# Attention scores issued in pairs of head groups, alternating between two 32-row groups of TensorE

## The edit

`scores(g)` is called for g = 0 and 2 alone, and issues the matmuls of groups g and g + 1 alternately, one from each, into both banks. It waits once, for both banks: the count that group g + 1 waited for before. Each group's last matmul adds to `sc_mm` as before.

```diff
                     def scores(g):
+
                         if g == 0:
                             pe.wait_ge(sem(f"qk_c{l}"), i + 1)
-                        wait(pe, (f"exp{l}", "kept")[l], i * NG + g - 1)
-
-                        r = g * 2 * DK
+                        wait(pe, (f"exp{l}", "kept")[l], i * NG + g)
                         for m in range(KC):
-                            mm = pe.matmul(SC[g % 2][:, m * D:(m + 1) * D], qt[r:r + 2 * DK, m, :],
-                                           kt[r:r + 2 * DK, m, :, :], start=True, stop=True)
-                        mm.then_inc(sem(f"sc_mm{l}"), 1)
+                            for b in range(2):
+                                r = (g + b) * 2 * DK
+                                mm = pe.matmul(SC[b][:, m * D:(m + 1) * D], qt[r:r + 2 * DK, m, :],
+                                               kt[r:r + 2 * DK, m, :, :], start=True, stop=True)
+                                if m == KC - 1:
+                                    mm.then_inc(sem(f"sc_mm{l}"), 1)
...
-                        if on[0]:
+                        if on[0] and g % 2 == 0:
                             scores(g)
```

## What the kernel has to compute

```python
qh, kh, vh = (split_heads(qp), split_heads(kp), split_heads(vp))
scores = jnp.einsum('bhsd,bhtd->bhst', qh, kh) / jnp.sqrt(jnp.float32(D_K))
attn = jax.nn.softmax(scores, axis=-1)
ctx = jnp.einsum('bhst,bhtd->bhsd', attn, vh)
...
return ctx @ wo.T + bo
```

## Baseline

| | before |
|---|---|
| time, median of 3 runs | 1408.95 us (1405.14 to 1412.11) |
| span of the profiled execution | 1392.5 us |
| TensorE matmul busy | 1214.6 us (87%) |
| VectorE busy | 582.3 us (42%) |
| ScalarE busy | 584.0 us (42%) |
| score matmuls (line 966), instructions | 512, 374 ns median duration |

### Profiler output for the unedited kernel

The page is one execution under the profiler, slowest core; times in us unless marked ns, Lnnn a source line. Parts: engine busy times, 40 slices in busy tenths (PEclk is TensorE's granted clock), DMA queues, the critical chain, the costliest instruction groups (busy, mean ns, idle before and its releaser), DMA issues.

```text
span 1392.5 us, 23993 instructions
## 1 busy us (share of the span) xinstructions
PE 1214.6 (87%) x6196; PEld 946.7 (68%) x6197; DVE 582.3 (42%) x1920; ACT 584.0 (42%) x1584; POOL 427.7 (31%) x538
## 2 busy tenths in 40 slices
PE   4999999998379999995699999999929999999950
PEld 3777778775268888884578788788715676676730
DVE  1246776766512222221246666666651222222213
ACT  2445656652034444442577777777402111211100
POOL 1005555546500000002655776663330000000026
PEclk9689999997589999997799999999659999999975
DMA  6253333332544444443443344342110111011024
GB/s 214 93 163 113 117 113 120 115 111 74 169 136 155 154 151 153 155 153 118 126 136 119 106 143 136 113 128 88 50 61 30 34 34 34 30 34 34 31 63 140
DMA packets 100081, 147.80 MB, mean 106 GB/s; under 512 B 14016, under 2 KB 82624, under 8 KB 99648
## 3 DMA queue, kind: packets, MB, share of 16 engines
q1 hardware_dynamic: 81792, 102.65, 23.1%
q0 software_dynamic: 15360, 41.96, 9.4%
q10 hardware_dynamic: 2880, 2.62, 0.6%
HBM read 89.90 MB, written 57.28 MB: 106 GB/s over the span
## 4 chain that ended last, share of the span: by engine, by line
PE 76%; POOL 6%; ACT 5%; issue 5%; SPq 3%; DMA 3%; DVE 2%; POOLq 1%; DVEq 0%; ACTq 0%
PE ps L923 30%; PE ps L1143 9%; PE ps L966 8%; PE ps L917 7%; PE ps L954 6%; PE ps L1048 6%; PE ps L1105 4%; PE ps L974 4%; PE ps L1136 2%; POOL arena L400 2%; ACT arena L555 2%; POOL lists L387 2%; SPq L303 1%; ACT probs L474 1%; DMA lists<-rows,gpos 1%
## 5 line engine op out<-in xcount | busy, mean ns | idle before, releaser
L378 POOL TENSOR_TENSOR ypos<-yrow,zeros 128x8 uint32<-128x8 uint32 (+1 forms) x17 | 3.7, 216 | 572.9 <-DMA ys<-qT 305.5
L923 PE MATMUL ps<-arena,attnT 128*128 (+1 forms) x360 | 158.8, 565 | 2.7 <-ACT attnT L474 2.6
L474 ACT ACTIVATE probsT<-ps 128x512 f32<-128x512 f32 x200 | 120.3, 602 | 81.0 <-PE ps L974 43.5
L954 PEld LDWEIGHTS ps<-vv,probsT 128*128 128x128 f32 x1024 | 132.3, 201 | 21.5 <-issue 20.5
L606 ACT ACTIVATE probs<-ps 128x512 f32<-128x512 f32 x74 | 44.2, 597 | 236.1 <-PE ps L1136 232.3
L923 PE MATMUL ps<-arena,gat 128*128 x584 | 141.1, 385 | 0.0
L954 PE MATMUL ps<-vv,probsT 128*128 128x17 f32 x1024 | 135.3, 268 | 0.2 <-ACT probsT L474 0.2
L1143 PE MATMUL ps<-arena,probsT 128*128 x576 | 130.3, 379 | 0.0
L1143 PEld LDWEIGHTS ps<-arena,probsT 128*128 128x128 f32 x576 | 106.6, 190 | 13.0
L923 PEld LDWEIGHTS ps<-arena,gat 128*128 128x128 f32 x584 | 106.1, 192 | 12.4
L887 DVE COPY probsT<-ps 128x512 f32<-128x512 f32 x72 | 49.8, 692 | 122.6 <-PE ps L1136 122.6
(11 more groups left out here) (207 smaller groups left out, 2164.6 us busy)
## 6 DMA issues: line engine op xcount, KB each, us to landing
gat<-lists SPq DMA_DIRECT2D x191, 128.0 KB, 2.1
ys<-probsT SPq DMA_DIRECT2D x72, 256.0 KB, 2.2
arena<-in_w SPq DMA_DIRECT2D x32, 512.0 KB
arena<-in_we SPq DMA_DIRECT2D x16, 768.0 KB, 4.3
ys<-zeros SPq DMA_DIRECT2D x39, 128.0 KB, 2.1
ys<-qT SPq DMA_DIRECT2D x36, 128.0 KB, 1.7
ctxk<-in_ctx SPq DMA_DIRECT2D x32, 128.0 KB, 2.1
ctxv<-in_ctx SPq DMA_DIRECT2D x32, 128.0 KB, 2.1
```

What stands on the lines that cost most here:

```text
L474: return act.activation(dst, src, ACT.Copy)
L923: mm = pe.matmul(dst, lhs(c), rhs(c), start=c == 0, stop=c == KC - 1)
L954: mm = pe.matmul(AV[:, hd * VW:(hd + 1) * VW], probsT[:, g % 2, n, :], vv[:, hd, :], start=True, stop=True)
```

## Expected

The prediction took TensorE to bound the steady part of both attentions. It summed +4 us in the first and -14 us in the second to -10 us, with less from the end tiles: 1400 us, range 1381 to 1415.

## Timing with the edit

Run time went up by 1.7%.

The changed kernel takes 1426.25 us (median of 4 runs, 1425.62 to 1426.97), the kernel before 1407.05 us beside it (4 runs, 1398.42 to 1412.11). The ratio is 1.0174 with a 95% interval of 1.0109 to 1.0240: slower by 1 to 2.4%. It is formed from undisturbed runs alone, so it is not quite the quotient of the medians.

What follows compares the result with a forecast made beforehand.

Steps and rivals of the forecast that it cites:

- 4 us were forecast: First attention: a longer wait less the overlap gain lengthens the stage by 0.25 us a tile, +4 us for 16 tiles.
- 14 us less were forecast: Second attention: the bank is free long before the next tile's scores, so 0.9 us a tile is saved, -14 us for 16.
- TensorE is the limit in both attentions: Steady part of both attentions: TensorE busy 100 of 100 and 148 of 150 us, VectorE and ScalarE some 60 to 70%.
- In the second attention 0.9 us a tile of the gain remain: Second attention: bank free at 852.2 us, next scores at 858.63, so all of 2g remains, 0.9 us a tile.
- A pair of groups saves 0.45 us: Score matmuls, both attentions: overlapping row groups and fewer 32-row entries and exits save 0.45 of 2.12 us a pair.
- The contrary case that the prediction held strongest: Row groups don't overlap (g 0.1 us), first attention pays 0.6 us a tile, second gains 0.2: 1415 us; slower by over 0.5%: 0.16.
- The first pair of a tile waits for the exponentials, 0.6 us plus what the second pair saves: First attention: exponentials of the tile before end at 228.74 us, TensorE is ready at 228.15; wait some 0.6 us plus that saving.
- The stage changes by 0.7 - g a tile: First attention: wait against overlap gain, with g = 0.45 us saved a pair, gives +0.25 us a tile, +4 us for 16.
- Alternating lets matmuls overlap: Score matmuls: alternating groups lets one matmul's end overlap the next's start in the other row group; estimated 0.45 us a pair.

## Review

### Why the prediction was wrong

The prediction was 1400 us (1381 to 1415), 10 us faster; measured were 1426.25 us against 1407.05. **The main cause is in the first attention. The scores of two groups need both banks at once, so the first pair of a tile waits for the last group's exponentials, 1.8 us a tile in the mean, and behind that idling TensorE's granted clock is 0.50 instead of 1.00 for 6 us, which costs another 2.9 us. Together that is more than the 2.1 us that the overlap gives; the wait alone would have been less.** This stage grew by 19.4 us where 4 us were forecast. The second attention grew by 9.1 us where 14 us less were forecast: the larger miss of the two. GpSimd's queue and not TensorE's sets its pace, and GpSimd stood idle for 1.7 us a tile more than before. With VectorE's fourth maximum taken before its routing work, which removes the wait, the kernel took 1378.94 us. With the idling filled by 1.8 us of useless matmuls, which keeps the clock up in nine of ten tiles, it took 1390.49 us.

Step by step:

- *TensorE is the limit in both attentions, so time taken from its queue counts, as long as no other engine becomes the limit.* It failed in the second attention, where another engine was at its limit already. TensorE was busy nearly all the time there, but 1.7 us a tile of that came from a low clock (the combining matmuls took 5.39 us at 0.68, and 3.70 us at 1.00 in the changed kernel). GpSimd's queue was as full: its eight gathers (1.25 us each) and the small operations between them gave 20.57 us from one tile's first gather to the next, with no wait for a semaphore but 0.64 and 0.17 us. With half the gathers left out the changed kernel's second attention fell from 313.7 to 286.1 us, and its period to 19.35 us, below the 20.43 us of the kernel before, so GpSimd's load is what holds the stage up. A saving on TensorE could bring nothing there, once the pipeline is filled.
- *In the second attention 0.9 us a tile of the gain remain.* Wrong in sign: the period rose from 20.43 to 22.1 us. That the pairing does it is shown: in a kernel with the early fourth maximum of the first attention the second took 319.6 us with the pairs and 304.6 us, as in the kernel before, with its scores put back group by group. Where the time goes is shown too: ahead of one addition GpSimd stands 2.1 us a tile where it stood 0.4, with no semaphore to wait for, and that is the whole 1.7 us by which the period rose; with the scores put back it stood 0.4 us again. Without that addition it stood ahead of the gather that follows, up to 4.1 us. What holds GpSimd is open. It happens while VectorE works through masked copies and maxima that come at other times than before. The Trainium skill (SBUF — State Buffer, "SBUF: two separate sides") says that VectorE and GpSimd share a pair of ports under an exclusive lock, taken when VectorE's operation is in a two-port mode or reads two inputs from SBUF while GpSimd reads there, and that the one that comes second is held up entirely. That the hold moved to GpSimd's next operation would fit such a lock; but in seven of the eight tiles between 780 and 960 us the addition starts while a masked copy of VectorE still runs (at 861.88 us within 861.39 to 862.12 us), and no run here took VectorE's operations away, so the lock is not shown.
- *A pair of groups saves 0.45 us.* The mechanism was right, the size too small by more than half: 1.05 us. Eight score matmuls took 1.07 us, as long as four did before, so the two row groups run fully side by side. The Trainium skill (TensorE: Matmul & The Clock Gate, "The mechanism") says that matmuls in distinct row groups run concurrently; the 1.07 us agree. The contrary case that the prediction held strongest, that the row groups don't overlap, was the wrong one.
- *The first pair of a tile waits for the exponentials, 0.6 us plus what the second pair saves.* Right in kind. With the true saving that is 1.65 us. Measured were 1.4 to 2.1 us, 1.76 us in the mean of nine tiles. In the tile with 2.09 us VectorE's chain from the output projection to the end of these exponentials took 9.6 us, where it had taken 9.1 before.
- *The stage changes by 0.7 - g a tile, with g the saving of a pair.* The terms of the prediction, a wait of 0.6 + g against a gain of 2g, give 0.6 - g; the 0.1 us more has no source and adds 1.6 us to the sum of 16 tiles. What failed is that a term was missing: the clock. The sum treated a wait of TensorE as costing its own length. In the trace the sequence behind the wait took 6.29 us; in the kernel with the filled wait the same sequence took 3.36 us at a clock of 1.00. The balance of a tile is then +1.8 us of wait, +2.9 us of low clock and -2.1 us of overlap, less some 0.5 us for the dips of 1.6 us every third tile that the kernel before had: about +2.1 us. Without the clock's terms it would be -0.3 us. Measured were 20.43 - 18.24 = +2.2 us.
- *Alternating lets matmuls overlap.* The alternation had no part in it. With the four matmuls of one group ahead of the four of the other the pair took 1.07 us too, and the kernel 1427.35 us.

### What to carry to other kernels

When work is moved together in one engine's queue, look at every buffer that it now needs at one time, and at who releases the last one. Here the overlap was worth 2.1 us a tile and was lost because VectorE had one 0.69 us maximum queued behind 5 us of routing; moving that maximum, and leaving the second attention alone, gave 1370.20 us against 1399.74 us of the kernel before. Price a wait of TensorE at its own length plus what the clock does behind it: here some 1.8 us of waiting and 2.9 us of low clock. And before counting a gain on an engine that is busy nearly all the time, see whether another queue runs without waits as well, and whether the busy engine runs at its full clock: in the second attention GpSimd, at 69% busy, was such a queue, and part of TensorE's busy time was a clock of 0.68.

### What the runs showed that was not expected

- Useless work made the kernel faster: 1.8 us of matmuls a tile added, 36 us taken off (1426.25 to 1390.49 us), as the clock stayed at 1.00 in nine of ten tiles.
- Matmuls in two row groups overlap when they are neighbours in the queue, whatever their order: eight in 1.07 us, alternating or one group after the other. The Trainium skill (TensorE: Matmul & The Clock Gate, "The mechanism") says that matmuls keep to strict program order in their starts and ends; under that rule only the last matmul of the first group and the first of the second could have met, and seven of eight distances of 0.265 us would have been left, 1.9 us. The measurement decides against it for this case; the starts in pairs 13 ns apart say the same.
- Behind the early maximum the second attention, untouched, took 319.6 us, against 313.7 us in the changed kernel. These are single executions, and the four runs of that kernel lie 15 us apart (1371.07 to 1386.14 us), so this need not be an effect of the faster first attention; with the filled wait, which made the first attention faster as well, the second took 314.5 us. Why was not tried.
